# A four-layer network on eight cores: the order of the memory stage's matmuls, and how the experts get their routing weights

### Which function is being tuned?

```python
# layer 1 (16 heads of 16 channels)
xc = silu(causal_conv4(x) + conv_b)
q = l2norm(x @ Wq.T); k = l2norm(x @ Wk.T); v = layernorm_per_head(x @ Wv.T) * vn_g + vn_b
i_gate = sigmoid(xc @ ig_w.T + ig_b); gamma = sigmoid(xc @ gamma_w.T + gamma_b)
mem_t = gamma_t * mem_(t-1) + (i_gate * k * v)_t            # a scan over the time steps
out = (layernorm_per_head(mem) * mn_g + mn_b) * q
o = (layernorm_per_head(out) * gn_g + gn_b) * sigmoid(xc @ og_w.T + og_b)
x = x + o @ Wo.T
# layer 2, behind attention (E = 16 experts of I = 176 channels, shared expert of 352)
probs = softmax(x2 @ gate_w.T); top_w, top_i = top_k(probs, 4); top_w /= sum(top_w)
wfull = sum(one_hot(top_i, E) * top_w)                      # token x expert
routed = sum over e of wfull[:, e] * ((silu(x2 @ g_e) * (x2 @ u_e)) @ w2_e)
shared = (silu(x2 @ sg) * (x2 @ su)) @ sh_down
x = x + hid + routed + shared
# layer 3: gated delta attention; layer 4: a SwiGLU of 1024 channels
```

### What does the change do?

Memory stage: the products come in another order (k, v, gates i and gamma, then q, then the output gate); v's head mean is taken out of its weights on the core (`w_v`), instead of out of v by a matmul on its values; k and v are read from PSUM where they were copied out before; the steps scale, shift and multiply become two DVE operations in place of three; the output projection runs its first input half for both tiles before the second.

```diff
     for m in TURNS:
...
+        linear(ps_k, w[:, W_K], m, XN).then_inc(k_lin.sem, 1)
+    pe.wait_ge(w_centred, 2)
+    for m in TURNS:
+        linear(ps_v, w_v, m, XN).then_inc(v_lin.sem, 1)
+    for m in TURNS:
+        pe.wait_ge(*k_sqd.at(m))
+        head_means(ps_ksum, k_sq, m).then_inc(k_sum.sem, 1)
+    for m in TURNS:
+        pe.wait_ge(*v_sqd.at(m))
+        head_means(ps_vvar, v_sq, m).then_inc(v_var.sem, 1)
+    pe.wait_ge(w_in[1], 16)
+    pe.wait_ge(*xc_got.at(KC - 1))
+    for m in TURNS:
+        pe.wait_ge(*k_floor.at(m))
+        linear(ps_ig, w[:, W_I], m, xc).then_inc(ig_lin.sem, 1)
+    for m in TURNS:
+        pe.wait_ge(*v_log.at(m))
+        linear(ps_gam, w[:, W_GAM], m, xc).then_inc(gam_lin.sem, 1)
+    for m in TURNS:
+        pe.wait_ge(*k_nrm.at(m))
+        linear(ps_q, w[:, W_Q], m, XN).then_inc(q_lin.sem, 1)
+    for m in TURNS:
+        pe.wait_ge(*v_nrm.at(m))
+        pe.wait_ge(*scanned.at(m))
+        head_means(ps_memmean, mem, m).then_inc(mem_mean.sem, 1)
+    for m in TURNS:
+        pe.wait_ge(*ig_got.at(m))
         pe.wait_ge(*q_sqd.at(m))
         head_means(ps_qsum, q_sq, m).then_inc(q_sum.sem, 1)
...
     for m in TURNS:
         pe.wait_ge(*gam_got.at(m))
         pe.wait_ge(*mem_sqd.at(m))
         head_means(ps_memvar, mem_sq, m).then_inc(mem_var.sem, 1)
     for m in TURNS:
-        pe.wait_ge(*og_got.at(m))
+        pe.wait_ge(*q_got.at(m))
+        linear(ps_og, w[:, W_OG], m, xc).then_inc(og_lin.sem, 1)
+    for m in TURNS:
+        pe.wait_ge(*mem_cent.at(m))
         pe.wait_ge(*mem_q.at(m))
         head_means(ps_outmean, out, m).then_inc(out_mean.sem, 1)
     for m in TURNS:
-        pe.wait_ge(*v_log.at(m))
+        pe.wait_ge(*q_floor.at(m))
         pe.wait_ge(*out_sqd.at(m))
         head_means(ps_outvar, out_sq, m).then_inc(out_var.sem, 1)
...
+    pe.wait_ge(*mem_log.at(KC - 1))
+    for c in range(KC):
+        pe.wait_ge(*gated.at(c))
+        for m in TURNS:
+            mm = nc.tensor.matmul(ps_o[m][:], w[:, W_O, c, m * P:(m + 1) * P], out[:, c, :], start=c == 0, stop=c == KC - 1)
+            if c == KC - 1:
+                mm.then_inc(o_lin.sem, 1)
...
+    def gate(lin, src, dst, bias, got, m):
+        act.wait_ge(*lin.at(m))
+        nc.scalar.activation(dst[:, m, :], src[m][:], ACT.Sigmoid, bias=col(bias, m)).then_inc(got.sem, 1)
+    for m in TURNS:
+        act.wait_ge(*k_lin.at(m))
+        nc.scalar.activation(k_sq[:, m, :], ps_k[m][:], ACT.Square).then_inc(k_sqd.sem, 1)
+        act.wait_ge(*conv_step.at(m))
+        nc.scalar.activation(xc[:, m, :], conv[:, m, :], ACT.Silu).then_inc(xc_got.sem, 1)
+    for m in TURNS:
+        act.wait_ge(*v_lin.at(m))
+        nc.scalar.activation(v_sq[:, m, :], ps_v[m][:], ACT.Square).then_inc(v_sqd.sem, 1)
+    nc.scalar.preload_act_table_set(LN_EXP)
+    for m in TURNS:
+        rsqrt(k_rs, k_rs[:, m, :], m, k_floor, k_log, k_rsd, scale=2.0 ** 20 * D0, bias=zero, back=floor_back)
+    for m in TURNS:
+        rsqrt(v_rs, ps_vvar[m][:], m, v_var, v_log, v_rsd)
+    for m in TURNS:
+        gate(ig_lin, ps_ig, ig, V_IB, ig_got, m)
+    for m in TURNS:
+        gate(gam_lin, ps_gam, gam, V_GB, gam_got, m)
+    nc.scalar.preload_act_table_set(LN_EXP)
     for m in TURNS:
         act.wait_ge(*q_lin.at(m))
         nc.scalar.activation(q_sq[:, m, :], ps_q[m][:], ACT.Square).then_inc(q_sqd.sem, 1)
         nc.scalar.activation(q_raw[:, m, :], ps_q[m][:], ACT.Copy).then_inc(q_got.sem, 1)
...
     for m in TURNS:
         act.wait_ge(*mem_cent.at(m))
         nc.scalar.activation(mem_sq[:, m, :], mem[:, m, :], ACT.Square).then_inc(mem_sqd.sem, 1)
-    for m in TURNS:
-        rsqrt(mem_rs, ps_memvar[m][:], m, mem_var, mem_log, mem_rsd)
+    rsqrt(q_rs, q_rs[:, 0, :], 0, q_floor, q_log, q_rsd, scale=2.0 ** 20 * D0, bias=zero, back=floor_back)
+    rsqrt(mem_rs, ps_memvar[0][:], 0, mem_var, mem_log, mem_rsd)
+    rsqrt(q_rs, q_rs[:, 1, :], 1, q_floor, q_log, q_rsd, scale=2.0 ** 20 * D0, bias=zero, back=floor_back)
+    rsqrt(mem_rs, ps_memvar[1][:], 1, mem_var, mem_log, mem_rsd)
+    for m in TURNS:
+        gate(og_lin, ps_og, og, V_OB, og_got, m)
+    nc.scalar.preload_act_table_set(LN_EXP)
...
+    def scaled(dst, src, m, g, rs, sem):
+        nc.vector.scalar_tensor_tensor(dst[:, m, :], src, col(g, m), rs[:, m, :], ALU.mult, ALU.mult).then_inc(sem, 1)
+    def shifted(dst, src, m, bias, by, sem):
+        nc.vector.scalar_tensor_tensor(dst[:, m, :], src[:, m, :], col(bias, m), by[:, m, :], ALU.add, ALU.mult).then_inc(sem, 1)
+    dve.wait_ge(w_in[0], 16)
+    heads = w[:, W_V].rearrange("p c (g d) -> p (c g) d", d=D0)
+    nc.vector.tensor_reduce(w_sum[:], heads, AXX, ALU.add).then_inc(w_centred, 1)
+    dve.wait_ge(w_centred, 1)
+    nc.vector.scalar_tensor_tensor(w_v[:].rearrange("p c (g d) -> p (c g) d", d=D0), bcast(w_sum[:], 2, D0), -1.0 / D0, heads,
+                                   ALU.mult, ALU.add).then_inc(w_centred, 1)
...
         dve.wait_ge(*k_sum.at(m))
         nc.vector.tensor_scalar(k_rs[:, m, :], ps_ksum[m][:], 1e-24 / D0, None, ALU.max).then_inc(k_floor.sem, 1)
...
+    for m in TURNS:
+        dve.wait_ge(*k_rsd.at(m))
+        nc.vector.tensor_tensor(k[:, m, :], ps_k[m][:], k_rs[:, m, :], ALU.mult).then_inc(k_nrm.sem, 1)
     for m in TURNS:
         dve.wait_ge(*v_rsd.at(m))
...
+        scaled(v, ps_v[m][:], m, V_VG, v_rs, v_nrm.sem)
+    for m in TURNS:
+        dve.wait_ge(*ig_got.at(m))
+        dve.wait_ge(*k_nrm.at(m))
+        nc.vector.tensor_tensor(k[:, m, :], k[:, m, :], ig[:, m, :], ALU.mult).then_inc(k_gated.sem, 1)
+        dve.wait_ge(*k_gated.at(m))
         dve.wait_ge(*v_nrm.at(m))
...
+        shifted(v, v, m, V_VB, k, kv.sem)
+    for m in TURNS:
         dve.wait_ge(*kv.at(m))
...
         dve.wait_ge(*gam_got.at(m))
-        nc.vector.tensor_tensor_scan(mem[:, m, :], gam[:, m, :], ig[:, m, :], 0.0, ALU.mult, ALU.add).then_inc(scanned.sem, 1)
+        nc.vector.tensor_tensor_scan(mem[:, m, :], gam[:, m, :], v[:, m, :], 0.0, ALU.mult, ALU.add).then_inc(scanned.sem, 1)
...
+        dve.wait_ge(*q_sum.at(m))
+        nc.vector.tensor_scalar(q_rs[:, m, :], ps_qsum[m][:], 1e-24 / D0, None, ALU.max).then_inc(q_floor.sem, 1)
+    for m in TURNS:
         dve.wait_ge(*mem_rsd.at(m))
         dve.wait_ge(*mem_cent.at(m))
-        nc.vector.tensor_tensor(mem[:, m, :], mem[:, m, :], mem_rs[:, m, :], ALU.mult).then_inc(mem_nrm.sem, 1)
+        scaled(mem, mem[:, m, :], m, V_MG, mem_rs, mem_nrm.sem)
         dve.wait_ge(*mem_nrm.at(m))
-        affine(mem, mem, m, V_MG, V_MB, mem_aff.sem)
-        dve.wait_ge(*mem_aff.at(m))
         dve.wait_ge(*q_nrm.at(m))
-        nc.vector.tensor_tensor(out[:, m, :], mem[:, m, :], q[:, m, :], ALU.mult).then_inc(mem_q.sem, 1)
+        shifted(out, mem, m, V_MB, q, mem_q.sem)
...
-        nc.vector.tensor_tensor(out[:, m, :], out[:, m, :], out_rs[:, m, :], ALU.mult).then_inc(out_nrm.sem, 1)
+        scaled(out, out[:, m, :], m, V_GG, out_rs, out_nrm.sem)
         dve.wait_ge(*out_nrm.at(m))
-        affine(out, out, m, V_GG, V_GNB, out_aff.sem)
-        dve.wait_ge(*out_aff.at(m))
         dve.wait_ge(*og_got.at(m))
-        nc.vector.tensor_tensor(out[:, m, :], out[:, m, :], og[:, m, :], ALU.mult).then_inc(gated.sem, 1)
+        shifted(out, out, m, V_GNB, og, gated.sem)
```

```diff
+def experts_stage(nc, K, X, XN, weights, HID, parts):
...
+blocks = weights.blocks
+TT = T // P
+UP_SLOTS, DOWN_SLOTS = 2, 3
+SLOTS = 4
+SHARED = blocks - ROUTED
...
+taken = K.att_w[:SLOTS]
+hid, raised = [s[:, 0:T] for s in taken], [s[:, T:2 * T] for s in taken]
...
+routeT = sb("routeT", [E, T])
+share = [sb(f"share{s}", [P, T]) for s in range(SLOTS)]
+route_dram = nc.dram_tensor("route_rows", [E, T], F32, kind="Internal").ap()
...
+down_parts = [sb(f"down_part{n}", [P, DOWN_SLOTS, C], F32R) for n in range(2)]
+hid_parts = [sb(f"hid_part{n}", [P, SLOTS, T], F32R) for n in range(2)]
+def pieces(n):
+    cuts = [0] + [c - n * P for c in range(0, E * I, I) if n * P < c < (n + 1) * P] + [P]
+    return [((n * P + a) // I, slice(a, z)) for a, z in zip(cuts, cuts[1:])]
+def share_of(n):
+    return share_in[n % SLOTS], 16 * sum(len(pieces(m)) for m in range(n % SLOTS, n + 1, SLOTS))
...
-        K.prefetch_delta(sp)
+    K.prefetch_delta(sp)
+    sp.wait_ge(routeT_ready, 1)
+    sp.dma_start(route_dram[:], routeT[:]).then_inc(routeT_stored, 16)
+    sp.wait_ge(routeT_stored, 16)
+    for n in range(ROUTED):
+        sp.wait_ge(*weighed.at(n - SLOTS))
+        for e, rows in pieces(n):
+            sp.dma_start(share[n % SLOTS][rows], route_dram[e:e + 1, :].broadcast_to([rows.stop - rows.start, T])).then_inc(share_in[n % SLOTS], 16)
...
+    for j in range(SLOTS):
         gate_up(j)
...
+    pe.wait_ge(routed, 1)
+    for t in range(TT):
+        mm = nc.tensor.transpose(ps_w[1][0:E, t * P:(t + 1) * P], route[:, t, :], K.mats[:, EYE, :])
+    mm.then_inc(turned, 1)
     for j in range(blocks):
-        if j + AHEAD_BLOCKS < blocks:
-            gate_up(j + AHEAD_BLOCKS)
```

(224 more changed lines are left out.)

281 lines of the change are left out of this document (46 added, 235 removed).

### Where does the old version spend its time?

The page is one execution under the profiler, slowest core; times in us unless marked ns, Lnnn a source line. Parts: engine busy times, 40 slices in busy tenths (PEclk is TensorE's granted clock), DMA queues, the critical chain, the costliest instruction groups (busy, mean ns, idle before and its releaser), DMA issues. The chain is left out here.

```text
span 1011.7 us, 16414 instructions; the slowest of 8 cores (1006.4 to 1011.7 us)
## 1 busy us (share of the span) xinstructions
PE 881.1 (87%) x4919; PEld 692.3 (68%) x4919; DVE 593.8 (59%) x1302; ACT 562.8 (56%) x1262; POOL 522.7 (52%) x765
## 2 busy tenths in 40 slices
PE   4955999999967999975689999999999999989767
PEld 2412777777745677753478888888888888879556
DVE  3263355544544444456678879787888879765211
ACT  2743444444424555545767685867767686845332
POOL 0201344443312566632488868787777868786000
PEclk8967999999996999998799999999999999999759
DMA  6000244411002000004210000101010011000000
GB/s 180 28 1 11 75 167 172 136 42 42 22 1 75 0 1 1 1 0 124 100 49 22 32 18 22 59 22 59 22 59 22 13 47 32 2 12 2 1 0 11
DMA packets 16746, 42.70 MB, mean 42 GB/s; under 512 B 4066, under 2 KB 7266, under 8 KB 15730
## 3 DMA queue, kind: packets, MB, share of 16 engines
q1 hardware_dynamic: 16660, 41.65, 12.8%
HBM read 41.35 MB, written 0.29 MB: 41 GB/s over the span
## 5 line engine op out<-in xcount | busy, mean ns | idle before, releaser
L1973 POOL TENSOR_TENSOR dl_kq<-dl_kq,dl_dec 128x256 f32<-128x256 f32 x112 | 81.6, 729 | 70.0 <-PE dl_k L1445 70.0
L1445 PE MATMUL dl_k<-dl_kq,dl_ks 128*128 128x128 f32 (+1 forms) x896 | 110.2, 275 | 2.9 <-POOL dl_ks L1976 2.0
L1445 PEld LDWEIGHTS dl_k<-dl_kq,dl_ks 128*128 128x128 f32 x896 | 106.1, 191 | 4.8 <-issue 2.7
L1410 PE MATMUL dl_a<-XN_part,dl_w_part 128*128 128x512 f32 (+2 forms) x384 | 84.0, 357 | 8.5 <-DVE dl_yq L1780 5.1
L756 POOL TENSOR_TENSOR att_prob<-att_prob,att_inv 128x128 f32<-128x128 f32 (+1 forms) x64 | 46.1, 720 | 75.8 <-DVE att_inv L780 74.2
L1976 POOL TENSOR_TENSOR dl_ks<-dl_ks,dl_dec 128x256 f32<-128x256 f32 x112 | 80.8, 722 | 0.0
L1687 ACT ACTIVATE dl_z<-dl_t 64x128 f32<-64x128 f32 x192 | 51.9, 271 | 36.3 <-PE dl_t L1471 32.7
L1410 PEld LDWEIGHTS dl_a<-XN_part,dl_w_part 128*128 128x128 f32 x384 | 59.5, 193 | 18.4 <-DVE dl_yq L1780 7.1
L568 PE MATMUL att_lin<-XN_part,att_qk_part 128*128 128x512 f32 x192 | 60.8, 455 | 10.1 <-ACT att_qk_part L661 10.1
L1859 DVE TENSOR_TENSOR dl_tm<-dl_tm,dl_t 128x256 f32<-128x256 f32 x112 | 46.0, 415 | 37.6 <-PE dl_t L1480 36.4
L1045 POOL TENSOR_TENSOR moe_up_part<-moe_up,moe_up_part 128x512 fp32r<-128x512 f32 x25 | 31.9, 1280 | 67.1 <-ACT moe_up_part L993 67.1
(11 more groups left out here) (275 smaller groups left out, 2361.8 us busy)
## 6 DMA issues: line engine op xcount, KB each, us to landing
dw_proj<-in_delta_w SPq DMA_DIRECT2D x8, 1152.0 KB, 6.8
att_w<-in_attn_w SPq DMA_DIRECT2D x16, 512.0 KB, 4.7
moe_up<-in_ff_up SPq DMA_DIRECT2D x5, 1024.0 KB, 7.3
dl_beta<-beta_rows SPq DMA_DIRECT2D x16, 256.0 KB, 3.6
moe_down<-in_ff_down SPq DMA_DIRECT2D x5, 512.0 KB, 8.5
dw_out<-in_delta_w SPq DMA_DIRECT2D x8, 256.0 KB, 6.6
moe_up<-in_ff_up SPq DMA_DIRECT2D x1, 1280.0 KB, 9.3
memory_w<-in_l0w SPq DMA_DIRECT2D x1, 1024.0 KB, 10.4
```

The costliest lines, as they stand in the source:

```text
L1410: mm = nc.tensor.matmul(out[:, 0:width], w_parts[w][:, b, (KC * m + c) * P:(KC * m + c + 1) * P], rhs(x, c), start=n == 0, stop=n == len(p ...
L1445: mm = nc.tensor.matmul(bank_k[b][:, c * CH:c * CH + reads * HALF], ks[p][:, at], second, start=True, stop=True)
L1973: nc.gpsimd.tensor_tensor(halves_of(keys, 1), halves_of(keys, 1), bcast(d[:, :, 0], 2, half), ALU.mult).then_inc(b_kd.sem, 1)
```

### How long did it take before?

| | before |
|---|---|
| median of 3 runs (lowest, highest) | 1013.41 us (1013.01, 1024.74) |
| the profiled execution's own time | 1013.63 us |
| its span on the slowest core, number 5 | 1011.7 us |
| spans of the eight cores | 1006.4 to 1011.7 us |
| mean granted TensorE clock of the cores | 0.934 to 0.944 |
| busy PE, DVE, ACT, POOL | 87%, 59%, 56%, 52% |

### What was predicted before the run?

TensorE was taken to bound the experts and a chain of dependences the memory stage; 1013.4 - 14 (experts) - 11 (memory stage) = 988 us, range 981 to 997.

### Faster or slower?

New time over old: 0.9662, so faster.

| | before | after |
|---|---|---|
| median of all five runs | 1013.41 us | 981.66 us |
| the five runs | 1012.02, 1013.01, 1013.41, 1013.76, 1024.74 us | 977.75, 980.18, 981.66, 1003.76, 1045.06 us |
| the profiled execution's own time | 1013.63 us | 980.18 us |
| its span on the slowest core | 1011.7 us (core 5) | 978.4 us (core 6) |
| spans of the eight cores | 1006.4 to 1011.7 us | 970.0 to 978.4 us |

Two of the five runs of the kernel after (1003.76 and 1045.06 us) were slow ones, with lower clocks on the cores of one die, and are left out of what follows, whose median is then 980.18 us. The ratio to the time before is 0.9662, with a 95% interval of 0.9614 to 0.9709: 3.4% faster. Times 1013.41 that is 979.2 us, between 974.3 and 983.9.

A forecast was written before the change was run, and what follows sets the result against it.

The forecast's parts named there:

- The limits: Experts: TensorE, busy all of a 10 us window, sets the pace; memory stage: a chain of dependences, not a full engine.
- The memory stage: Memory stage: q behind the gates and shorter steps bring the last addition to X from 81.3 us to about 70: 11 us.
- The spread matmul: Experts: removing the matmul that spreads the routing weights, 12.1 us over 25 blocks, saves about 11 us.
- The waits at the ends of the experts: Experts: of 2.4 us waiting for GpSimd and 2.2 us at the closing matmuls, about 3 us goes.
- The four steps on q's roots: Memory stage: ScalarE's q roots, 0.72 us per step, move behind the gates: 2.9 us.
- The rival, with weight rows late or VectorE slowed down: Experts' blocks take as long as before, TensorE gets less clock in the memory stage: 1020 us; within 2% had 0.15.
- All three terms: Experts: removed matmul about 11 us and waits about 3 us; memory stage: 11 us.

### Why was the prediction right in its direction and too small in its size?

The kernel takes 979 us for 1013 (ratio 0.9662), and the main cause is that TensorE, which is busy all the time while the experts run, does 18 matmuls to a block instead of 19: a block takes 4.19 instead of 4.80 us. With waits and a stretch of lower clock that went at both ends of the stage, the experts take 20.5 us less. The second cause is a shorter chain of dependences in the memory stage, 15.0 us less. Core against core it is 19.4 to 21.2 and 12.4 to 15.3 us. Some 2 us were given back in stretches whose code did not change. All this is read from the two traces; no kernel with a part of the change was run.

- **The limits were named rightly.** TensorE bounds the experts, and it stays so: busy 10 of 10 us before, 30 of 30 after. The memory stage is a chain of waits: its time fell by 15.0 us with nearly the same matmuls.
- **The spread matmul was priced too low; this is the term that missed by most.** The spread matmul is the one per block that laid the routing weights over the tokens, and whose removal is the main gain. The prediction took its busy time in the profile, 12.1 us for 25, cut it to 11 for overlapped ends, and left the other matmuls as they were. Measured in the steady part it cost 0.61 us, which makes 15.2 us for 25. Its own step from start to start is 0.43 us, 10.8 us for 25, so the cut to 11 priced that share rightly. What failed is the step that left the neighbours at nothing: they lost about 0.2 us each time, since the spread matmul's weight load was not hidden under the matmul in front, nor the next one under it (0.37 and 0.24 us idle ahead of those loads, where the other groups show none). That it is the 34 rows among 128 that do this is supported and not shown: where two such matmuls follow each other the second load does run under the first matmul, but loads of 128 rows in the memory stage have the same 0.24 us ahead of them.
- **The waits at the ends of the experts: 3 us forecast, 5.3 measured** (what is left of the 20.5 once 15.2 are taken off). The wait of 2.4 us for the first spread matmul was seen, but not the clock behind it: in the 10 us around it the granted clock was 0.83 against 1.00 after, and twelve matmuls behind it took 4.45 instead of 3.03 us on the core that set the time. On three of the eight cores they took 2.9 us behind the same wait. The 2.1 us of waits for the last products are gone, as foreseen.
- **The memory stage: 11 us forecast, 15.0 measured, the second large miss.** The mechanism was right: scans earlier by moving q behind the gates and by dropping v's centring and the copies. The four steps on q's roots, priced at 2.9 us, gave 2.8. But the last scan alone ended 12.9 us earlier, more than the 11 for the whole stage: v's root was done 8.9 us earlier, and which of the changes gave how much of that is not known. And TensorE, which stood still less, was granted 1.00 instead of 0.66 to 0.73 of its clock in the middle and 0.76 instead of 0.61 in the output projection, which alone took 1.0 us less.
- **The rival, with weight rows late or VectorE slowed down, which was to end at 1020 us, did not come about, but half of its mechanism did.** The median of VectorE's product with the weights went from 0.67 to 1.61 us while GpSimd subtracts beside it, and VectorE from 45% to 91% busy. It stayed below TensorE, so that it cost nothing.
- **The range was too narrow on the side of the gain.** All three terms were too small, by 4.2, 2.3 and 4.0 us, together 10.5, and the 2.2 us that other stretches took more made up for part of it. 981 as the lower bound left 7 us for that.

What stays partly open: the attention stage, whose code did not change. From the start of the memory stage's last addition to the router's first reduction it took 236.1 to 237.3 us on all eight cores before. After, it took 233.0 to 233.3 on five of them, and 236.0, 236.2 and 238.5 on the others. The last is core 6, the slowest, which sets the time. The order follows the granted clock. From 67 to 120 us it was 0.90 on the five cores and 0.87 on the other three, and from 240 to 304 us 0.81 on core 6 against 0.84 to 0.88 on the others. Why the cores were granted different clocks was not found. Nor does the clock of that first stretch account for the time before the change, when two cores at 0.90 took 236.1 and 236.2 us like those at 0.87.

### What carries over to other kernels?

Price a matmul that is to go by the distance of starts, with its neighbours' compared with such groups as do not border on it, and look whether its weight load is hidden; the busy time of its own row misses what it does to the stream. When a wait of TensorE goes, the clock behind it may come back too, which here differed from core to core. When an operand moves from PSUM to SBUF to spare one engine, check the room on VectorE and GpSimd together: here VectorE had half its time free and used nearly all of it.

### What did the runs show of the hardware that was not expected?

- A single 34-row matmul of 512 columns between 128-row ones, all on float32r tiles, takes 0.61 us out of TensorE's stream, while a 128-row one takes 0.23 (1.40 us for six). The weight load behind a 34-row matmul runs under it if it is for another of 34 rows, and does not if it is for one of 128 (two in a row stand once in each core's trace).
- In the memory stage, on float32 tiles, a 128-row matmul of 512 columns takes 0.43 us at the full clock, with 0.24 us of idle ahead of each weight load.
- VectorE's product of two 128x512 f32 tiles takes 0.67 us with one input in PSUM, also beside GpSimd's subtractions. With both in SBUF it takes 1.61 us beside them in the median and 0.69 us with GpSimd idle, even with the DMA engines 64% busy; GpSimd's own 128x512 subtraction goes from 1.28 to up to 1.85 us.
- A DMA that spreads one 2 KB row of device memory over up to 128 partitions (256 KB) lands 3.2 us after its issue in the median, while the DMA engines are 16 to 22% busy.
